# Row maxima of the first 128 queries by a backward scan over the scores, in place of mask products

**Profile.** The page is one execution under the profiler, slowest core; times in us unless marked ns, Lnnn a source line. Parts: engine busy times, 40 slices in busy tenths (PEclk is TensorE's granted clock), DMA queues, the critical chain, the costliest instruction groups (busy, mean ns, idle before and its releaser), DMA issues. The chain is left out here.

```text
span 1636.1 us, 37157 instructions
## 1 busy us (share of the span) xinstructions
PE 1445.5 (88%) x11608; PEld 1224.4 (75%) x11608; DVE 1144.7 (70%) x3225; ACT 806.1 (49%) x1695; POOL 753.9 (46%) x880
## 2 busy tenths in 40 slices
PE   4659999999999977999993558897999999987999
PEld 4635555555555547999992547896999999987998
DVE  7776766667667635777775954556888888865777
ACT  4316665666566655666664724553444444432222
POOL 1036666666666633555552167761444444441110
PEclk9999999999999998999996558998999999998999
DMA  5167777776766707888883423326676666733231
GB/s 158 65 176 197 183 183 190 203 176 178 196 171 179 178 22 234 250 254 247 249 242 124 165 102 103 99 82 190 215 221 213 217 214 213 223 98 101 83 87 58
DMA packets 193686, 275.71 MB, mean 169 GB/s; under 512 B 22672, under 2 KB 154256, under 8 KB 193584
## 3 DMA queue, kind: packets, MB, share of 16 engines
q1 hardware_dynamic: 173488, 229.72, 50.1%
q0 software_dynamic: 20096, 44.73, 8.1%
HBM read 193.29 MB, written 71.63 MB: 162 GB/s over the span
## 5 line engine op out<-in xcount | busy, mean ns | idle before, releaser
L802 POOL DMA_INDIRECT rows_out<-experts_y,experts_target x282 | 289.1, 1025 | 342.2 <-DVE experts_y L756 191.4
L1222 DVE TENSOR_REDUCE att_maxima<-att_bank_s 128x2 f32<-128x512 f32 (+1 forms) x384 | 257.3, 686 | 128.9 <-PE att_bank_s L961 128.7
L829 POOL DMA_INDIRECT rows_in<-xn,routing_slot x256 | 247.6, 967 | 118.5 <-issue 61.6
L623 PE MATMUL experts_y_ps<-experts_pack,experts_hT 128*128 128x128 f32 x2256 | 274.6, 275 | 0.0
L623 PEld LDWEIGHTS experts_y_ps<-experts_pack,experts_hT 128*128 128x128 f32 x2256 | 264.3, 192 | 0.0
L612 PE MATMUL experts_hid_ps<-experts_x_high,experts_w_high 128*128 128x256 f32 x844 | 251.4, 298 | 0.0
L612 PE MATMUL experts_hid_ps<-experts_x_high,experts_w_low 128*128 128x256 f32 x844 | 239.4, 284 | 0.0
L612 PE MATMUL experts_hid_ps<-experts_x_low,experts_w_high 128*128 128x256 f32 x844 | 239.3, 283 | 0.0
L1164 ACT ACTIVATE att_probs_a<-att_bank_t 128x512 f32<-128x512 f32 x256 | 152.5, 599 | 165.3 <-PE att_bank_t L990 165.3
L990 PE MATMUL att_bank_t<-member,att_k_dense 98*128 98x512 f32 x384 | 184.7, 483 | 2.1 <-ACT att_probs_a L1164 1.1
L957 PE MATMUL att_bank_s<-member,att_q_dense 96*128 96x512 f32 x384 | 171.2, 449 | 12.9 <-DMA member<-stacks 7.5
(11 more groups left out here) (194 smaller groups left out, 2903.6 us busy)
## 6 DMA issues: line engine op xcount, KB each, us to landing
experts_pack<-in_packs SPq DMA_DIRECT2D x70, 768.0 KB, 4.5
experts_pack<-in_packs SPq DMA_DIRECT2D x71, 578.0 KB
member<-stacks SPq DMA_DIRECT2D x256, 96.0 KB
experts_tok<-rows_in SPq DMA_DIRECT2D x141, 132.0 KB, 2.5
stacks<-att_parts SPq DMA_DIRECT2D x64, 256.0 KB
att_q_dense<-stacks SPq DMA_DIRECT2D x32, 384.0 KB
att_k_dense<-stacks SPq DMA_DIRECT2D x32, 384.0 KB
xnT<-route_xnT_now SPq DMA_DIRECT2D x16, 512.0 KB, 2.6
```

The source lines that it names most:

```text
L623: last = nc.tensor.matmul(y_ps[j % 2][:, s, :], hT[j % 2][:, c, s * P:(s + 1) * P], wp(j)[:, o + c * D:o + (c + 1) * D], start=(c == 0), s ...
L802: nc.gpsimd.indirect_dma_start(rows_out, at, y[j % NY][:, s, :], None).then_inc(y_out[j % NY], 16)
L829: nc.gpsimd.indirect_dma_start(rows, at, xn[:, t, :], None).then_inc(scattered, 16)
L1222: nc.vector.reduce_max(maxima[s % 2][:, t, members[0]:members[-1] + 1, g], bank_s[u % 3][:].rearrange("p (m k) -> p m k", m=len(members)), ...
```

**Starting point.**

| what | value |
|---|---|
| time, median of 3 (lowest to highest) | 1642.31 us (1641.78 to 1642.39) |
| time of the profiled execution | 1637.75 us |
| its span | 1636.1 us |
| PE busy over the span | 1445.5 us, 88% |
| DVE busy over the span | 1144.7 us, 70% |
| ACT, POOL busy over the span | 806.1 us (49%), 753.9 us (46%) |
| the stretch 160 to 560 us, inside the first attention: PE busy | 97 to 98% |
| the same stretch: DVE, ACT, POOL busy | 67 to 70%, 60 to 61%, 62% |
| granted clock of PE in that stretch | 1.00 |

**Computes.**

```python
def _L0_attn_ref(encodings, attn_W, attn_b, out_W, out_b):
    ...
    qkv = encodings @ attn_W + attn_b
    qkv = qkv.reshape(b, n, H, 3 * HS).transpose(0, 2, 1, 3)
    q, k, v = jnp.split(qkv, 3, axis=-1)
    scores = jnp.einsum('bhki,bhqi->bhkq', k, q) / math.sqrt(HS)
    mask = jnp.arange(n)[:, None] <= jnp.arange(n)[None, :]
    scores = jnp.where(mask, scores, jnp.float32(NEG_INF))
    prob = jax.nn.softmax(scores, axis=2)
    combined = jnp.einsum('bhkq,bhkl->bhql', prob, v)
    out = combined.transpose(0, 2, 1, 3).reshape(b, n, d)
    return out @ out_W + out_b
```

**Patch.** The units of queries 0 to 127 (t == 0, 4 of the 12) no longer get the mask product. For them VectorE runs a scan over the bank from its last column to its first: state = max(min(state, reset[column]), score[column]). The reset table has -3e38 on the diagonal of each head and +3e38 elsewhere, so that at each query's own key the state is dropped, and at column 0 of each head it holds the maximum over the keys up to the query. The scan writes all 512 states to a buffer in SBUF, and a small copy takes the four columns 0 into the maxima. The units of queries 128 to 255 stay as they were.

```diff
+C_RESET = C_LANE + FT // P
+C_ALL = C_RESET + HM * P
+BIG = 3.0e38
...
+    c[:, C_RESET:C_ALL] = np.tile(np.where(p[None, :] == p[:, None], -BIG, BIG), (1, HM))
...
+        running = [sb(f"running{i}", [P, HM * P]) for i in range(2)]
...
+        first_kept = sem("first_kept")
@@ def scores(s, u), TensorE @@
-                    nc.tensor.matmul(bank[:].rearrange("p (m k) -> p m k", m=len(members)), q_dense[s % 2][0:S_ROWS, g, t * P:(t + 1) * P],
-                                     k_member[s % 2][0:S_ROWS, members[0]:members[-1] + 1, g, 0:(t + 1) * P],
-                                     start=True, stop=False, skip_group_check=True)
+                    last = nc.tensor.matmul(bank[:].rearrange("p (m k) -> p m k", m=len(members)), q_dense[s % 2][0:S_ROWS, g, t * P:(t + 1) * P],
+                                            k_member[s % 2][0:S_ROWS, members[0]:members[-1] + 1, g, 0:(t + 1) * P],
+                                            start=True, stop=(t == 0), skip_group_check=True)
+                    if t == 0:
+                        last.then_inc(s_ready, 1)
+                        return
@@ def reduce(s, u), VectorE @@
+                    if t == 0:
+                        n = HG * s + g
+                        wait(dve, first_kept, n - 1)
+                        nc.vector.tensor_tensor_scan(running[g % 2][:, ::-1], const[:, C_RESET:C_ALL][:, ::-1], bank_s[u % 3][:, ::-1], -BIG,
+                                                     ALU.min, ALU.max).then_inc(max_ready, 1)
+                        return
...
+            def keep_first(s, g):
+
+                if live(s):
+                    dve.wait_ge(max_ready, UNITS * s + 3 * g + 1)
+                    nc.vector.tensor_copy(maxima[s % 2][:, 0, :, g], running[g % 2][:].rearrange("p (m k) -> p m k", m=HM)[:, :, 0]).then_inc(first_kept, 1)
@@ def split_maxima(s) @@
+                dve.wait_ge(first_kept, HG * (s + 1))
@@ def step(t), VectorE @@
                 reduce(b, 1)
+                keep_first(b, 0)
                 reduce(b, 2)
...
                 reduce(b, 4)
+                keep_first(b, 1)
...
                 reduce(b, 7)
+                keep_first(b, 2)
                 reduce(b, 8)
                 if live(a): subtract_high(a, 0)
                 reduce(b, 9)
                 if live(a): subtract_high(a, 1)
                 reduce(b, 10)
+                keep_first(b, 3)
                 reduce(b, 11)
                 if live(b): split_maxima(b)
```

More of the change, by code:

```diff
@@ L46 @@
 C_LANE = C_RUN + E0 + 1
-C_ALL = C_LANE + FT // P
+C_RESET = C_LANE + FT // P
+C_ALL = C_RESET + HM * P
+BIG = 3.0e38
 def shape_constants():
```

**Outcome.** The edit hardly moved the run time (+0.28%).

| | before | after |
|---|---|---|
| median, 16 runs each on the same chip | 1641.66 us | 1646.6 us |
| ratio after / before, 95% interval | | 1.0028 (1.002 to 1.0036) |
| span of the profiled execution | 1636.1 us | 1641.8 us |
| DVE busy over the span | 1144.7 us, 70% | 1209.6 us, 74% |
| PE busy, 160 to 560 us | 390.29 us | 367.07 us |

The kernel became slower by 4.9 us, or 0.28%. TensorE has 23 us less to do in the 400 us shown, and yet the step (the work from one sequence's query and key projection to the next one's) has not become shorter. The experiments were run beside further executions of the kernel before, whose median was 1640.4 us, and their ratios are to those. One execution of the kernel before with its division moved took 3586 us, which counts in that kernel's median of ten but not in its ratio.

The account below looks back on a forecast made before the run. The prediction took TensorE's loop through VectorE's gapless stretch as the bound: 1.02 us added less 0.64 saved is +0.38 us a sequence, +12 us over 32, plus perhaps 1 us at the start: 1655 us, between 1638 and 1670.

Parts of the forecast that it names:

- the right sign: Whole kernel: slower, 1655 us expected; chances 0.68 slower, 0.22 faster, 0.10 within 0.2%.
- TensorE's loop passes through a gapless stretch of VectorE, with about 0.15 us of slack in it: First attention: TensorE's loop runs through VectorE from bias end to first division; about 0.15 us slack before the turn back.
- A scan of 512 columns takes about 1.2 us: VectorE's new scan: time per element doubles, 0.17 + 2 x 0.52 = 1.2 us, against a 0.69 us reduction.
- VectorE's part of the loop, from ScalarE's bias to the division, grows by 1.17 us: First attention, each sequence: two scans and a copy, 2 x 0.51 + 0.15 = 1.17 us; less 0.15 slack, +1.02 us.
- A mask product costs TensorE 0.32 us, and two of them lie in its own part: 0.64 us: TensorE in first attention: two of four removed products per sequence lie in its own loop part, saving 0.64 us.
- The sum of +0.38 us a step, over 32 sequences: First attention: 1.02 - 0.64 = +0.38 us a sequence, +12 us over 32 sequences.
- the range: Whole kernel's time: between 1638 and 1670 us, around the expected 1655 us.
- The larger table of constants adds 1 us at the start: Kernel start: the larger constants table, 256 KB, adds perhaps 1 us.

**Why the prediction was wrong: the right loop and the right sign, two terms mis-sized.**

The main cause of the measured outcome (a step is the share of the work from one sequence's query and key projection to the next one's, 15.53 us before and 15.63 after): the change takes work from TensorE, but puts scans of 1212 ns in the place of 687 ns reductions, and two of the four in each step lie in a stretch of VectorE's work on which TensorE waits. In the steady steps this new wait eats the whole gain and 0.10 us more, 2.7 us over 27 steps. About 2.5 us more were lost before the steady steps begin. In the changed kernel TensorE waits 1.1 us in every step for VectorE's division of the attention output, 27.5 us in 400 us. With the division put ahead of the scan, and nothing else altered, the kernel took 1619.2 us in place of 1646.6 us. With the mask products dropped and no scan it took 1624.0 us, and with the scan and the mask products both 1666.9 us, where the kernel before took 1640.4 us. So the products' removal alone is worth 16.5 us and the scans alone cost 26.5 us. The change as a whole came to +4.9 us and not to their difference of 10 us; one reason is that in the kernel with scans and mask products a small copy waits 0.23 us longer in every step beside a GpSimd select.

Point by point:

- *TensorE's loop passes through a gapless stretch of VectorE, with about 0.15 us of slack in it.* Right. In the kernel before, the division ended 0.21 us ahead of TensorE's turn back (its transpose of the divided output), and the gap shrank to 0.05 us where VectorE sets the step: 0.16 us of slack. Moving the division earlier in the kernel before gained nothing (1642.2 against 1640.4 us, ratio 1.0004), so TensorE did set its step.
- *A scan of 512 columns takes about 1.2 us.* Right: 1212 ns. Less the 0.17 us of a scan of 8 columns, taken off both, that is 1.04 us against 0.52 us for the reduction: twice as long for each column, as an estimate. The Trainium skill, "DVE: opcode table, instruction layouts, handler registers and perf-mode slots", section "Datapath and trigger behaviour", on feedback, says that the built-in scan runs at half throughput. The trace agrees with that rule.
- *VectorE's part of the loop, from ScalarE's bias to the division, grows by 1.17 us (two scans, one copy).* This step failed: it grew by 0.71 us (4.72 to 5.43). The two scans added their 1.05 us and the copy its 0.18 us. But the durations of everything else were taken as fixed, and one was not. The split of the maxima, two operations on 32 columns, took 0.30 and 0.56 us in the kernel before, as each ended only with a select that GpSimd ran beside it. In the changed kernel a scan and a copy come ahead of the split, which starts 6.3 us after the step's projection and no longer 5.6; GpSimd's two selects are over by then (6.2 us) and it runs a scatter. The split took 0.18 and 0.19 us: 0.49 us given back. That a select has this effect is shown in the kernel without mask products and scans, by moving one select behind a scatter on GpSimd: the split's first operation fell from 0.66 to 0.18 us and the kernel from 1624.0 to 1614.7 us. In the changed kernel itself no select was moved; there it rests on the times of the operations. The Trainium skill, "SBUF — State Buffer", section "Who interferes with whom", says that VectorE and GpSimd share one pair of SBUF ports, that scalar operations and copies of VectorE, and operations with two SBUF inputs, can need it, and that the one that comes second waits for the other's whole instruction. The trace agrees as to the times: in every steady step the waiting operations ended 0.02 to 0.04 us after the select. No run here shows which port it was.
- *A mask product costs TensorE 0.32 us, and two of them lie in its own part: 0.64 us.* This step failed too: TensorE's part fell by 0.45 us (7.75 to 7.30), 0.23 us for each product, and by 0.43 to 0.46 us in all four kernels without the products. The 0.32 us were the distance of two starts. In the kernel before 0.32 us lay between the scores' product and the mask's, and 0.32 us between the mask's and the next weight load; with the mask gone the next load comes 0.41 us after the scores' product, and not 0.32. What a removed instruction gives back is the distance across it, less what its neighbours then need between them.
- *The sum of +0.38 us a step, over 32 sequences.* It measured +0.71 - 0.16 - 0.45 = +0.10 us a step, over 27 steady steps 2.7 us. The cost was put 0.46 us too high and the gain 0.19 us too high, so that the two misses partly cancelled. With 1 us for the start the forecast was +13 us, two to three times too large (+4.9 us); that the time lay inside the range owes something to the cancelling.
- *The larger table of constants adds 1 us at the start.* No row stood behind this term, and it was wrong in place: VectorE's first reduction or scan of the attention came at 104.42 us before and 104.45 us after. But the steady steps began 2.5 us later (fifth projection 132.04 and 134.57 us), and this is about half of what the change lost. Of it 2.1 us arose between the third and the fourth projection (10.38 us before, 12.45 after), where VectorE, with the scans in its row, ran from 111.95 to 122.9 us without a gap. In the same stretch the granted clock was at 0.50, the lower of its two levels (1.2 GHz), from about 115 to 122 us; before it fell, TensorE had stood idle 0.98 us for a scan (until 114.31 us), and it fell within a further wait of 0.41 us for a reduction (until 115.19 us). In the kernel before it stayed at 1.00. How much of the 2.5 us is the scans' and how much the clock's is open: in the two kernels with neither mask products nor scans the clock fell to 0.50 there as well, and their fifth projection came at 135.7 and 133.2 us; in the kernel before with its division moved it stayed at 1.00, and the fifth projection came at 133.7 us.

**What to carry to other kernels.**

Before work is moved from a busy engine to an idle one, follow the busy engine's loop through the idle one: a share of 70% says nothing of a stretch that has no gap and on which the other waits. There, the order of the queue can be worth more than the work taken away: a division moved one place ahead of a scan turned a loss of 5 us into a gain of 21 us, while the same move in the kernel before, where TensorE set the step, gained nothing. And an instruction's duration in the rows may contain a wait for another engine; compare it with the shortest of its kind before it is used as a constant.

**What the runs showed of the hardware.**

- A tiny VectorE operation on SBUF that starts while a GpSimd select runs lasts until the select ends: a copy of 4 columns 0.50 us instead of 0.16, a scalar operation on 32 columns 0.66 instead of 0.18, one with two SBUF inputs 0.56 instead of 0.19. One that met only the last 0.03 us of a select took its 0.18 us. GpSimd's scatters did not do this (0.18 and 0.19 us beside them). The scans, which read one input from PSUM, took 1212 to 1213 ns on average in all three kernels that have them and 1207 to 1221 ns one by one, with a select, a scatter or nothing beside them.
- A mask product of 512 columns between two other instructions was worth 0.23 us of TensorE's time, though 0.32 us lay between its start and the next one's.
- Between 114 and 124 us, in the attention's first sequences, the granted clock was at 0.50 (1.2 GHz) for 3 to 7 us in all five kernels with scans or with fewer products, and at 1.00 throughout in the kernel before, with or without the moved division. From about 134 to 520 us it was 1.00 in all seven.
